# Routing between attention and experts: index matmuls in pairs, another home for the one-hots, an earlier weight load, and filler matmuls on TensorE

## The diff under test

Four things are edited. (1) `BH`, `EQ` and `PT` are placed in the home of the output projection's weights `WO` instead of expert 7's slab of `EW`. (2) SyncE issues the load of expert 7 once the fifth late gate (that of tile 15) is done, behind the load of expert 6, without waiting for index matmuls or gathers. (3) Each of the 32 index matmuls with 128 weight columns becomes two with 64 columns each, which write partitions 0 to 63 and 64 to 127 of the sum. (4) `keep_busy` issues matmuls of 128x128 by 512 columns whose sums nobody reads: 6 before the transposes of tile 14 and again of tile 15, 5 before the rank matmuls, 31 before the index matmuls, 20 before the first gathered transposes. In the late transposes the wait for `s_x1` now comes behind the wait for `s_xt` and the fill.

```diff
--- before.py
+++ after.py
@@ -297,10 +297,6 @@
 
     XR = [place(f"XR{i}", [128, 1024], F32, XR0 + 4096 * i) for i in range(2)]
     XR += [place(f"XR{i}", [128, 1024], F32, QP0_AT + 4096 * (i - 2)) for i in range(2, 4)]
-    BH = place("BH", [128, 4096], BF16, E7)
-    EQ = place("EQ", [128, 32 * NS], BF16, E7 + 8192)
-    PT = place("PT", [128, 64 * NS], BF16, E7 + 8192 + 2560)
-
     AT0 = top[0]
     AT = place("AT", [128, 16384], BF16)
     T4 = place("T4", [4, 256], BF16, AT0)
@@ -312,6 +308,9 @@
     EX = place("EX", [128, 1024], BF16, AT0 + 24576)
     WO0 = top[0]
     WO = place("WO", [128, 8192], BF16)
+    BH = place("BH", [128, 4096], BF16, WO0)
+    EQ = place("EQ", [128, 32 * NS], BF16, WO0 + 8192)
+    PT = place("PT", [128, 64 * NS], BF16, WO0 + 8192 + 2560)
     XGT = [place(f"XGT{i}", [128, 1024], BF16, WO0 + 8192 + 2048 * i) for i in range(2)]
     YB = [place(f"YB{i}", [128, 1024], BF16, WO0 + 12288 + 2048 * i) for i in range(2)]
     RT0 = top[0]
@@ -541,9 +540,7 @@
         e.wait_ge(s_x1p, 8)
         converted_load(6)
 
-        e.wait_ge(s_ix, 1)
-        for i in range(4):
-            e.wait_ge(s_rg[i], 16)
+        e.wait_ge(s_gpf, 5)
         converted_load(7)
         for a in range(NS):
             e.wait_ge(s_yr, a + 1)
@@ -963,10 +960,17 @@
             if last == NC:
                 i.then_inc(s_op, 1)
 
+        def keep_busy(bank, n):
+
+            for _ in range(n):
+                e.matmul(bank, ident, CB[:, 0:512], start=True, stop=True)
+
         def late_transposes(u):
-            e.wait_ge(s_x1, u + 1)
             if u >= 13:
                 e.wait_ge(s_xt, u - 12)
+            if u >= 14:
+                keep_busy(pv_b[u % 2][:, 0:512], 6)
+            e.wait_ge(s_x1, u + 1)
             for ci in range(NC):
                 i = e.transpose(mp_t[u % 2][:, 128 * ci:128 * (ci + 1)],
                                 AT[:, 1024 * u + 128 * ci:1024 * u + 128 * (ci + 1)], ident)
@@ -1010,6 +1014,7 @@
         late_gate(15)
 
 
+        keep_busy(mp[0][:, 0:512], 5)
         e.wait_ge(s_gr, 5)
         e.wait_ge(s_m, 3)
         rk = mp_g[0]
@@ -1018,12 +1023,15 @@
             i = e.matmul(rk[:, 136 + 8 * t:264], CB[:, B_ONES:B_ONES + 128],
                          bc(MM[:, 8 * t:8 * t + 1], [[0, NT - t], [1, 8]]), start=(t == 0), stop=(t == NT - 1))
         i.then_inc(s_rk, 1)
+        keep_busy(mp[0][:, 0:512], 31)
         for kt in range(32):
             if kt % 8 == 0:
                 e.wait_ge(s_bh, kt // 8 + 1)
             j = 1024 * (kt // 8) + kt % 8
-            i = e.matmul(mp_g[1][:, 0:2 * NS], bc(BH[:, j:j + 1], [[8, 128]]),
-                         bc(PT[:, kt:kt + 1], [[32, 2 * NS]]), start=(kt == 0), stop=(kt == 31))
+            for s in range(2):
+                i = e.matmul(mp_g[1][64 * s:64 * (s + 1), 0:2 * NS],
+                             bc(BH[:, j + 512 * s:j + 512 * s + 1], [[8, 64]]),
+                             bc(PT[:, kt:kt + 1], [[32, 2 * NS]]), start=(kt == 0), stop=(kt == 31))
         i.then_inc(s_ix, 1)
         e.wait_ge(s_ec, 1)
         e.matmul(rk[0:1, 384:384 + NS], EC[:, 0:1], ident[:, 0:NS], start=True, stop=True).then_inc(s_er, 1)
@@ -1037,6 +1045,7 @@
                                 XG[a % 4][:, 128 * ci:128 * (ci + 1)], ident)
             i.then_inc(s_xgt, 1)
 
+        keep_busy(mp[0][:, 0:512], 20)
         gathered_transposes(0)
         e.wait_ge(s_eid, 1)
         for a in range(NS):
```

## The program it belongs to

```python
x = _layernorm(x + attn(x, ...))     # x: [8, 2048, 1024]; 16 heads in 4 groups, window 256, 4 global positions
x = _layernorm(x + ffn(x, gate_w, expert_w))

def ffn(x, gate_w, expert_w):        # gate_w [8, 1024], expert_w [8, 1024, 1024]
    logits = xf @ gate_w.T
    w, sel = jax.lax.top_k(logits, 2)
    w = jax.nn.softmax(w, axis=1)
    w_full = zeros(n, 8).at[arange(n)[:, None], sel].add(w)
    expert_out = einsum('nc,edc->ned', xf, expert_w)
    return einsum('ne,ned->nd', w_full, expert_out)
```

## Baseline

| | |
|---|---|
| time, median of 3 runs | 528.11 us (528.1 to 528.67) |
| the profiled execution: its time | 528.26 us |
| its span, slowest core (core 4) | 526.5 us |
| spans of the eight cores | 523.1 to 526.5 us |
| PE busy | 463.9 us, 88% |
| VectorE (DVE) busy | 324.2 us, 62% |
| ScalarE (ACT) / GpSimd (POOL) busy | 282.7 / 276.2 us |

### Its profile

How to read it: one execution, slowest core, us unless ns; L and a number is a source line. 1 busy time by engine, 2 the same in 40 slices (tenths; PEclk the granted TensorE clock), 3 DMA queues, 4 the chain that set the end, 5 groups by cost and what they waited for, 6 DMA issues and landing times.

```text
span 526.5 us, 11289 instructions; the slowest of 8 cores (523.1 to 526.5 us)
## 1 busy us (share of the span) xinstructions
PE 463.9 (88%) x4333; PEld 244.7 (46%) x4333; DVE 324.2 (62%) x667; ACT 282.7 (54%) x396; POOL 276.2 (52%) x298
## 2 busy tenths in 40 slices
PE   0999989999999999999999995459999999999930
PEld 0756744444445445444444453425555555555510
DVE  8487766665766676667654578721211766766784
ACT  0134249998676777667789844002222354454463
POOL 8203017668687777776788890042224545544330
PEclk9999899999999999999999998559999999999985
DMA  8999923999989797629977189958457699989773
GB/s 146 175 191 193 180 98 33 110 112 109 135 124 140 120 160 128 140 37 133 206 127 165 61 266 330 299 173 270 123 144 216 193 262 279 270 258 280 218 244 120
DMA packets 27051, 91.69 MB, mean 174 GB/s; under 512 B 3376, under 2 KB 3764, under 8 KB 26104
## 3 DMA queue, kind: packets, MB, share of 16 engines
q0 software_dynamic: 12304, 44.87, 51.3%
q1 hardware_dynamic: 12968, 39.81, 23.6%
q10 hardware_dynamic: 1728, 6.29, 3.7%
HBM read 94.38 MB, written 35.39 MB: 246 GB/s over the span
## 4 chain that ended last, share of the span: by engine, by line
PE 76%; ACT 9%; DVE 6%; DMA 6%; POOL 1%; issue 1%; POOLq 0%
PE mp L1053 26%; PE wb L736 18%; ACT ES L1074 8%; PE sp L772 7%; PE pv L786 5%; PE pv L789 4%; DMA XB<-xfm 3%; PE mp_t L1036 3%; PE mp L959 3%; PE wb L743 2%; PE wb L699 2%; PE wt L832 1%; DMA ys<-YB 1%; PE mp_g L1025 1%; DMA YP<-ys,RI 1%
## 5 line engine op out<-in xcount | busy, mean ns | idle before, releaser
L618 POOL TENSOR_TENSOR ES<-ES,CB 128x256 bf16<-128x256 bf16 (+1 forms) x160 | 140.3, 888 | 110.0 <-ACT ES L1074 109.1
L1074 ACT ACTIVATE ES<-sp 128x1024 bf16<-128x1024 f32 (+2 forms) x160 | 145.9, 954 | 46.0 <-PE sp L772 45.4
L1053 PE MATMUL mp<-EW,XGT 128*128 x624 | 143.2, 384 | 0.0
L1184 ACT CAST YB<-mp 128x1024 bf16<-128x1024 f32 x39 | 39.5, 1012 | 111.9 <-PE mp L1053 107.4
L1053 PEld LDWEIGHTS mp<-EW,XGT 128*128 128x128 bf16 x624 | 60.1, 99 | 66.6 <-issue 3.4
L645 POOL DMA_INDIRECT XG<-x1s,RI x39 | 37.1, 952 | 85.4 <-PE mp_t L1036 51.3
L1672 DVE COPY XGT<-mp_t 128x1024 bf16<-128x1024 bf16 x39 | 27.0, 692 | 78.7 <-PE mp_t L1036 78.0
L786 PE MATMUL pv<-ES,VB 128*64 128x512 bf16 (+2 forms) x448 | 64.6, 314 | 0.0
L789 PE MATMUL pv<-ES,CB 128*64 128x512 bf16 (+2 forms) x448 | 61.8, 307 | 0.0
L772 PE MATMUL sp<-QP,KB 64*128 64x512 bf16 (+2 forms) x448 | 53.7, 310 | 3.1 <-ACT ES L1074 2.7
L736 PE MATMUL wb<-XB,WQ 128*64 128x512 bf16 x384 | 45.7, 380 | 0.0
(11 more groups left out here) (198 smaller groups left out, 622.2 us busy)
## 6 DMA issues: line engine op xcount, KB each, us to landing
ewb<-ewt POOLq DMA_DIRECT2D x6, 2048.0 KB, 25.6
EW<-ewb SPq DMA_DIRECT2D x6, 2048.0 KB, 18.8
ys<-YB SPq DMA_DIRECT2D x39, 256.0 KB
XR<-xstd SPq DMA_DIRECT2D x16, 512.0 KB, 9.3
out<-ZA ACTq DMA_DIRECT2D x12, 512.0 KB, 4.5
XB<-xfm POOLq DMA_DIRECT2D x8, 512.0 KB, 22.7
x1s<-AT SPq DMA_DIRECT2D x16, 256.0 KB, 11.4
EW<-ewt POOLq DMA_DIRECT2D x2, 2048.0 KB, 20.2
```

The costliest lines, as they stand in the source:

```text
L618: e.tensor_tensor(v, v, m, ALU.mult).then_inc(s_mask, 1)
L1053: i = e.matmul(mp[a % 2][:, 512 * half:512 * (half + 1)], XGT[a % 2][:, 128 * ci:128 * (ci + 1)], EW[:, DynSlice(v + (1024 * ci + 512 * ha ...
L1074: e.activation(dst, src, AF.Exp, scale=0.125).then_inc(s_sr[n % 2], 1)
L1184: e.copy(YB[a % 2][:], mp[a % 2][:]).then_inc(s_yr, 1)
```

## Forecast, written ahead of the run

A serial chain from last row tile to first expert tile, TensorE mostly waiting at clock 0.50, was taken as the bound. Savings of 2.4, 1.3 and 1.8 us sum to 5.5, less 0.7 for DMA: 523.3 us, range 521 to 527.5.

## On the chip

Slower: a run takes 0.88% more time than it did.

The changed kernel takes 532.71 us (532.38 to 533.31, 4 runs) against 528.11 us beside it: slower by 0.9%, ratio 1.0088 with a 95% interval of 1.0073 to 1.0103. Now and then the cores of one die get a lower clock for a whole execution, which then takes 555 to 605 us; such executions are left out of every ratio here.

A forecast was written before the change was run, and what follows sets the result against it.

The forecast's parts named there:

- 0.7 us: First gathers: issued earlier, they meet a DMA busier with the load of expert 7; 0.7 us taken back from the saving.
- The fills hold the clock: Idle stretches of TensorE: if fills hold the clock, the first expert tile, late transposes and rank matmuls get faster.
- as forecast (6.8 and 4.4): Fills at full clock: 31 take about 6.8 us in a 7.57 us wait, 20 take 4.4 in 5.09.
- 0.9 us was forecast from faster transposes and rank matmuls: Before the gather: tile 15's transposes drop from 1.03 to 0.61 us, rank matmuls of 1.13 us lose about 0.5.
- the forecast 3.62: First expert tile: with the clock held by the fills it drops from 6.00 to 3.62 us.
- The saving: First expert tile: 2.4 us saved if the fills hold the clock.
- forecast 1.8 us less: Index matmuls, 4.59 us: clock held and narrower weights, they end soon after the last one-hot; about 1.8 us saved.
- The other side: Strongest way to a slower kernel: clock falls despite fills, chain grows some 5 us, about 531 us; no chance given.

## Looking back

### Why the prediction was wrong

**The cause of the outcome: the early weight load held back the first gathers.** The prediction saw that the load of expert 7 would now stand behind that of expert 6 when the gathers are issued, and took 0.7 us for it. This is the step that failed. The gather on the chain took 9.70 us from issue to landing instead of 3.4, 6.3 us more. From 344 to 349 us the load's queue had 93.5% of the DMA engines' time on the slowest core, and the gathers' queue, whose first gather was issued at 344.63 us, moved nothing. With the load of expert 7 put back behind the first four gathers, and everything else as changed, the kernel took 526.5 us against 528.1 before, 0.26% faster (interval 0.05 to 0.48%). With only the early load, and the one-hots' move that it needs, added to the kernel before, it became slower by 0.7 to 2.1%, and the gather took 10.3 us. With half of the load early the time was 529.1 us, in between, and the gathers' delay too. So of the changed kernel's 532.7 us some 6 are the load's (532.7 less 526.5), and they turned a gain of 1.5 us into a loss of 4.6.

**How 0.7 us came about.** The prediction gives no row for this term. A row that would give its size stands in the profile before: a gather issued at 350.80 us, 1.9 us ahead of the load of expert 7, took 4.0 us to land against 3.4. It is no measure of this case, as that gather went out first and nothing waited for it. The row to read was the DMA's share of the slowest core: it was 0.96 to 1.01 from 325 to 343 us and 0.47 from 343 to 348, where the gathers ran. That gap was what the gathers lived in. The load's 2 MB at the 300 to 330 GB/s of that stretch are some 6.5 us; this estimate could be made from the profile before, and 6.3 us was measured. The old wait of the load for the first four gathers was on no chain, since nobody waited for the load, and all the same it set the order on the DMA engines.

**The fills hold the clock: right, until the gather was late.** The granted clock was 1.00 from 320 to 352 us where it had been 0.50 from 325 us on, and 31 and 20 fills took 6.85 and 4.49 us, as forecast (6.8 and 4.4). The stage up to the gather's issue became 0.8 us shorter, where 0.9 us was forecast from faster transposes and rank matmuls. But the second fill ends at 347.4 us and the gather came 7 us later; the clock fell between 352 and 353 us, and the first expert tile took 5.06 us instead of the forecast 3.62 (6.00 before). With the load late it took 3.62 us on every core. With the load late and a few short matmuls in place of the second fill, it took 4.26 to 6.01 us, so that fill does hold the clock. The saving was over-stated as well: 2.4 us is that of the slowest core, while the others had 4.5 to 5.9 us for this tile before.

**The index matmuls: forecast 1.8 us less, measured nothing.** They took 4.59 us before and 4.56 after. The reading that VectorE still wrote their one-hots held only for their start: it wrote the last at 339.75 us, and the matmuls went on to 342.58. The forecast needed them to run faster than the 143 ns each that they took, with a full clock and 64 weight columns in place of 128. Neither did it: with 128 columns again, at a clock of 1.00 in the first third and 0.50 after, the sum was the same 4.59 us. Measured alone at full clock, a matmul of 78 moving columns takes 36 ns with contiguous operands, 68 with weight columns 16 bytes apart and 133 with moving columns 64 bytes apart. The moving operand, read from a table in steps of 64 bytes, set the pace of these matmuls at either width and clock. One of 64 weight columns alone takes the same 133 ns, and the 64 of them in the kernel took 71 ns each; so the two of a pair must have overlapped, which is why the pairs cost nothing either. The Trainium skill, SBUF — State Buffer, under "Door 1: The DMA port swizzle", says that SBUF is read in lines of 16 bytes and that each step to a new line costs extra. This case's rows agree in direction, at 36 against 133 ns.

**The other side was named for a wrong reason.** The strongest way to a slower kernel was put as a clock that falls in spite of the fills, at 531 us. That this figure lies near the measured 532.7 is luck: the clock held through both fills, and the slower kernel came by the DMA queue, which stood in the sum with a ninth of its weight, and no bound was drawn around that term.

**What remains open.** With the load late the gain is 1.5 us, and the sum of what the traces show is more (0.8 us upstream and 0.9 to 2.4 us in the first tile). Part of the difference is the metric, which follows the slowest core: the mean span of the eight cores fell by 1.9 us (524.7 to 522.8), that of the slowest by 1.4, and in two of nine executions one core was nearly 4 us longer than every other; no trace shows what held it. In the one execution with a trace, one core lost 1.6 us when a result store landed late behind the load of expert 7, in the same queue (7.9 us against 3.1 to 3.3). Nor is it shown what holds a gather's first packet back while the load is in flight: 3.4 to 5.1 us from the issue on the eight cores, against 1.7 to 1.8 before.

The Trainium skill, DMA: Bandwidth & Descriptors, "Queues, rings and completion order", says that a DMA engine takes the queues that have work in turn, and drains one packet, typically 9 to 17 descriptors, before it switches. By that rule smaller pieces of the load should let the gathers through sooner. This case agrees in part: with the two loads in pieces of 1 KB instead of 16 KB (the packets that the profile lists), the first gather landed 3.2 to 6.0 us ahead of the load of expert 7, where it had landed within 0.7 us of it. But the first packet came no sooner (5.0 to 5.5 us after the issue), the gathers took 8.1 to 8.3 us, and the kernel 532.0 us. So the wait ahead of the first packet is not explained by these turns, and its cause stays open. What is shown is that it comes with the early load, and that half of the load early costs less than all of it.

### What to carry to other kernels

A wait that no engine suffers from can still be what keeps a bulk transfer out of the way of a small, critical one; before a load is moved earlier, find the gap in the DMA's share that the critical transfer uses and price the load's bytes at that stretch's rate against it (some 6.5 us here, and 6.3 measured). A short matmul's cost should be compared with that of one with contiguous operands before it is put down to its weights or the clock. Filler matmuls hold the clock only as far as they reach: if the wait behind them grows, the saving they were there for is gone.

### What the runs showed of the hardware

- A matmul of 78 moving bf16 columns took 36 ns with contiguous operands and 133 ns with the moving columns 64 bytes apart, at a granted clock of 1.00; 32 index matmuls with such moving columns took 4.59 us at 0.50 and 4.59 us at a clock that fell from 1.00 to 0.50 on the way. The clock made no difference to them.
- TensorE's records can show it busy without a break and the clock still falls: in the 128-column index matmuls from 1.00 to 0.50 at about 339.5 us on core 6. With the same work in 64-column pairs it stayed at 1.00.
- A gather that was issued with a 2 MB load ahead moved its first packet 2.9 to 5.1 us later when the load went in packets of 16 KB (two kernels, eight cores each), and 5.0 to 5.5 us later when they were of 1 KB; without that load it was 1.7 to 1.8 us. In the first case it landed with the load, in the second 3.2 to 6.0 us ahead of it.
